# Four graph-attention layers on one core: order of the first loads, lead of the masks, engine of the evacuation and turns of the epilogue

**Trace summary.** One profiled execution on the slowest core, in us unless ns is written; L12 is line 12 of the kernel. 1 busy time (PEld: TensorE's weight loads), 2 busy tenths in 40 slices (PEclk: granted clock), 3 DMA queues, 4 the chain that ended last, 5 costly groups with the idle time before them and its releaser, 6 DMA issues.

```text
span 713.9 us, 20497 instructions
## 1 busy us (share of the span) xinstructions
PE 592.5 (83%) x8864; PEld 561.8 (79%) x8864; DVE 600.6 (84%) x1193; ACT 583.3 (82%) x664; POOL 58.6 (8%) x22
## 2 busy tenths in 40 slices
PE   3477988889698798989897798979897798989990
PEld 2477878779597698989897798979797798989890
DVE  2899998999969879888869789788869789898963
ACT  1788896896598898898799898888799898979870
POOL 0000003030100100202000100202000100202010
PEclk9799999999999999999999899999999899999995
DMA  5999999998761000000001010100001010100000
GB/s 129 411 408 408 358 339 369 328 367 287 261 184 31 1 28 6 31 3 28 5 2 31 2 31 2 31 2 26 7 2 31 2 31 2 45 3 17 2 17 17
DMA packets 40973, 76.51 MB, mean 107 GB/s; under 512 B 23088, under 2 KB 23088, under 8 KB 40880
## 3 DMA queue, kind: packets, MB, share of 16 engines
q1 hardware_dynamic: 40880, 75.18, 30.3%
HBM read 74.07 MB, written 1.09 MB: 105 GB/s over the span
## 4 chain that ended last, share of the span: by engine, by line
DVE 35%; PE 26%; ACT 16%; issue 10%; POOL 6%; DMA 4%; SPq 1%; POOLq 0%; DVEq 0%; ACTq 0%
PE ps L1019 21%; ACT steps L1112 14%; DVE edges L1442 7%; DVE edges L1431 7%; POOL small L679 6%; DVE mask L1269 5%; DVE sums L619 4%; DMA stage<-in_adjT_dram 4%; PE ps L1066 1%; DVE sums L635 1%; DVE small L656 1%; PE ps L921 1%; DVE sums L629 1%; PE ps L914 1%; DVE stage L1345 1%
## 5 line engine op out<-in xcount | busy, mean ns | idle before, releaser
L1019 PE MATMUL ps<-vals,edges 128*128 128x130 f16 x8192 | 530.1, 222 | 70.5 <-DVE edges L1431 29.8
L1019 PEld LDWEIGHTS ps<-vals,edges 128*128 128x128 fp8e4 x8192 | 500.5, 97 | 93.3 <-issue 31.5
L1112 ACT ACTIVATE steps<-srow,cols 128x1024 fp8e4<-128x1024 f32 x488 | 518.1, 1137 | 5.0 <-DVE edges L1442 5.0
L1431 DVE SCALAR_TENSOR_TENSOR edges<-steps,mask 128x512 uint32<-128x512 uint32 x256 | 175.5, 686 | 39.5 <-PE ps L1019 29.4
L1442 DVE TENSOR_TENSOR edges<-steps,mask 128x512 uint32<-128x512 uint32 x240 | 164.3, 685 | 11.6 <-PE ps L1019 10.9
L679 POOL TENSOR_TENSOR small<-small,halfneg 128x8 f32<-128x8 f32 x16 | 57.9, 3618 | 645.9 <-DVE small L672 645.9
L1269 DVE TENSOR_SCALAR mask<-mask 128x1024 uint8<-128x1024 int32 x82 | 55.7, 685 | 1.5 <-DMA mask<-in_adjT_dram 1.4
L619 DVE SCALAR_TENSOR_TENSOR sums<-ps,cols,sums 128x130 f32<-128x130 f32 x128 | 36.7, 343 | 2.2 <-ACT sums L607 2.2
L645 ACT ACTIVATE sums<-sums,pcur 128x512 f32<-128x512 f32 x16 | 11.7, 731 | 29.7 <-DVE sums L638 29.5
L1269 DVE TENSOR_SCALAR mask<-stage 128x1024 uint8<-128x1024 int32 x46 | 31.5, 686 | 5.1 <-DMA stage<-in_adjT_dram 5.0
L1084 ACT COPY proj<-ps 128x264 f32<-128x264 f32 x32 | 10.9, 378 | 26.4 <-PE ps L921 25.9
(11 more groups left out here) (84 smaller groups left out, 260.4 us busy)
## 6 DMA issues: line engine op xcount, KB each, us to landing
mask<-in_adjT_dram SPq DMA_DIRECT2D x82, 512.0 KB, 6.6
stage<-in_adjT_dram SPq DMA_DIRECT2D x46, 512.0 KB, 6.3
srow<-row_scratch SPq DMA_DIRECT2D x11, 512.0 KB, 4.8
x<-in_x_dram SPq DMA_DIRECT2D x4, 256.0 KB, 4.0
out_dram<-x SPq DMA_DIRECT2D x8, 128.0 KB, 2.1
row_scratch<-proj SPq DMA_DIRECT2D x11, 4.0 KB
wall<-in_W_dram SPq DMA_DIRECT2D x6, 16.0 KB, 2.1
sums<-in_a_dram SPq DMA_DIRECT2D x4, 0.5 KB, 2.0
```

Of the source, the lines that this page charges most:

```text
L1019: last = nc.tensor.matmul(sums, lhs, vals[:, t, part::2, :], start=t == 0 and b % 3 == 0, stop=t == NB - 1, skip_group_check=True)
L1112: last = nc.scalar.activation(m.steps[:, c % TRING, u, :], m.srow[:, g % 2, :], ACT.Relu, scale=-K, bias=d_column(g, last_layer)[:, t:t + ...
L1431: nc.vector.scalar_tensor_tensor(edges32[:, slot(g, c, 0, first)], steps32[:, tslot], EDGE_WORD, mask, ALU.bitwise_xor, ALU.bitwise_and).t ...
```

**Old kernel.**

- time, median of 3 runs: 717.0 us (714.15 to 718.77)
- the profiled execution: 715.71 us, span 713.9 us
- busy: DVE 600.6 us (84%), PE 592.5 us (83%), ACT 583.3 us (82%)
- mean granted TensorE clock: 0.955
- adjacency tile loads: 128 of 512 KB, median 6.3 to 6.6 us from issue to landing
- masks on DVE: 128, 685 to 686 ns each
- PSUM evacuation on DVE (layers 1 to 3): 36 copies, mean 510 ns (the row has two forms)

**Computes.**

```python
def _layernorm(x, axis=-1, eps=1e-05):
    m = jnp.mean(x, axis=axis, keepdims=True)
    v = jnp.var(x, axis=axis, keepdims=True)
    return (x - m) / jnp.sqrt(v + eps)
...
    def _L0_gnn_ref(h, adj, W, a):
        ...
        Wh = h @ W
        a1, a2 = (a[:F_OUT, 0], a[F_OUT:, 0])
        e = (Wh @ a1)[:, None] + (Wh @ a2)[None, :]
        e = jax.nn.leaky_relu(e, negative_slope=ALPHA)
        scores = jnp.where(adj > 0, e, jnp.float32(NEG_INF))
        attention = jax.nn.softmax(scores, axis=1)
        h_prime = attention @ Wh
        return jax.nn.elu(h_prime)
...
    x = _layernorm(x + _L0_gnn_ref(x, adj, L0_gnn_W, L0_gnn_a), axis=-1)
    x = _layernorm(x + _L1_gnn_ref(x, adj, L1_gnn_W, L1_gnn_a), axis=-1)
    x = _layernorm(x + _L2_gnn_ref(x, adj, L2_gnn_a), axis=-1)
    x = _layernorm(x + _L3_gnn_ref(x, adj, L3_gnn_W, L3_gnn_a), axis=-1)
    return x
```

**Change tried.** SyncE issues x first, then eight adjacency tiles, then the weights and score vectors of layers 1 to 3, then the other tiles. ACT's queue issues layer 0's weights and vector, which have a semaphore of their own. The score columns are computed for layer 0 alone before the projections, into another PSUM bank, and for the other layers after the square of the weights. DVE copies the transposed x of two groups before it waits for the weights. The lead of the masks grows from 10 tiles at turn 0 to 26 at turn 44, and all are made by turn 61 (before: from 10 to 8 over 60 turns); of the masks of a turn all but the last are made ahead of the steps. ACT evacuates the positive sums in every layer, behind its steps of turn 1, where DVE did so in layers 1 to 3. Several turns of the epilogue and of the set-up are moved by one or two.

```diff
@@ -48,8 +48,9 @@
 SRING = 3
 LENT = 7
 LENT_FIRST = 4
+LOADS_FIRST = 8
 EARLY_MASKS = (4, 5, 7)
-AHEAD_FIRST, AHEAD_LAST, MASKED_AT = 10, 8, WG * NC - 4
+AHEAD_FIRST, AHEAD_MOST, MOST_AT, MASKED_AT = 10, 26, 44, 61
 VT = 4
 NV = NB // VT
 EARLY = 24
@@ -72,14 +73,15 @@
 ACT_TILES = (2, 2, 1, 2)
 
 EVACUATE_AT = 1
-QUOTIENT_AT, EXP_AT, ELU_AT, SQUARE_AT, VARIANCE_AT, NORM_AT = 2, 5, 5, 8, 8, 10
+QUOTIENT_AT, EXP_AT, ELU_AT, SQUARE_AT, VARIANCE_AT, NORM_AT = 2, 6, 4, 8, 6, 8
 QUOTIENT_SOON, EXP_SOON, ELU_SOON, SQUARE_SOON, VARIANCE_SOON, NORM_SOON = 1, 3, 2.5, 4, 4, 5
-TRANSPOSE_AT, XT_AT, PROJECT_AT, PROJ_AT = 9, 14, 12, 15
-TRANSPOSE_SOON, XT_SOON, PROJECT_SOON, PROJ_SOON = 4, 7, 6, 9
-SPREAD_AT, SROW_AT = (1, 4), (3, 6)
+TRANSPOSE_AT, XT_AT, PROJECT_AT, PROJ_AT = 8, 13, 10, 15
+TRANSPOSE_SOON, XT_SOON, PROJECT_SOON, PROJ_SOON = 4, 7, 5, 9
+TRANSPOSE_FIRST_SOON, XT_FIRST_SOON, PROJECT_FIRST_SOON, PROJ_FIRST_SOON = 5, 8, 7, 10
+SPREAD_AT, SROW_AT = (0, 3), (4, 7)
 HSUM_AT, SUM_AT, TINY_AT = 12, 14, (NC - 2, 8, 8, 8)
 DMAX_AT, DMAX_SPREAD_AT, SHIFT_AT, V_AT, VALUES_AT, SPLIT_AT, LOW_AT = 9, 8, 11, 13, 13, 15, 15
-LATE_SHIFT_AT, LATE_V_AT, LATE_VALUES_AT, LATE_SPLIT_AT, LATE_LOW_AT = 9, 11, 11, (12, 13), (12, 13)
+LATE_SHIFT_AT, LATE_V_AT, LATE_VALUES_AT, LATE_SPLIT_AT, LATE_LOW_AT = 9, 10, 11, (12, 13), (12, 13)
 FACTORS_AT = 14
 
 
@@ -692,6 +694,7 @@
             return ctx.enter_context(nc.semaphore("f_" + name))
 
         x_loaded = [sem(f"x_loaded{n}") for n in range(XPARTS)]
+        w_first = sem("w_first")
         w_loaded = sem("w_loaded")
         adj_loaded = [sem(f"adj_loaded{n}") for n in range(SRING + LENT)]
         zeroed = sem("zeroed")
@@ -749,8 +752,8 @@
         ROW = 4
 
         flat_sums = m.sums[:].rearrange("p b n -> p (b n)")
-        wT = flat_sums[0:D, 0:3 * D].rearrange("p (n c) -> p n c", n=3)
-        avec = flat_sums[0:D, 4 * D:4 * D + 2 * L].rearrange("p (l n) -> p l n", l=L)
+        wT = m.srow[0:D, 1, 0:3 * D].rearrange("p (n c) -> p n c", n=3)
+        avec = m.srow[0:D, 1, 4 * D:4 * D + 2 * L].rearrange("p (l n) -> p l n", l=L)
         steps32 = m.steps[:].bitcast(U32)
         edges32 = m.edges[:].bitcast(U32)
         mask32 = m.mask[:].bitcast(U32).rearrange("p g t h n -> p g t (h n)")
@@ -784,7 +787,10 @@
         def masks_before(turn):
 
 
-            return min(WG * NB, turn * CT + AHEAD_FIRST - (AHEAD_FIRST - AHEAD_LAST) * turn // MASKED_AT)
+            most = MOST_AT * CT + AHEAD_MOST
+            if turn <= MOST_AT:
+                return AHEAD_FIRST + (most - AHEAD_FIRST) * turn // MOST_AT
+            return min(WG * NB, most + (WG * NB - most) * (turn - MOST_AT) // (MASKED_AT - MOST_AT))
 
         def values32(k, first):
 
@@ -852,6 +858,8 @@
                 return None if first else (WG - 1, TRANSPOSE_SOON, XT_SOON, PROJECT_SOON, PROJ_SOON)
             if last_layer:
                 return None
+            if first and g == WG - 1:
+                return g - 1, TRANSPOSE_FIRST_SOON, XT_FIRST_SOON, PROJECT_FIRST_SOON, PROJ_FIRST_SOON
             if g == WG - 1:
                 return g - 1, TRANSPOSE_SOON, XT_SOON, PROJECT_SOON, PROJ_SOON
             return g - 1, TRANSPOSE_AT, XT_AT, PROJECT_AT, PROJ_AT
@@ -859,22 +867,28 @@
         @block.sync
         def _(sp):
             adj_v = adjT.rearrange("(t p) (g i) -> g t p i", p=P, g=WG)
-            for n, l in enumerate((0, 1, 3)):
-                for u in range(2):
-                    sp.dma_start(m.wall[u * D:(u + 1) * D, l, H_COL:], ws[n]).then_inc(w_loaded, 16)
-                sp.dma_start(wT[:, n, :], wTs[n]).then_inc(w_loaded, 16)
-            for l in range(L):
-                sp.dma_start(avec[:, l, :], avecs[l]).then_inc(w_loaded, 16)
             x_v = x_in.rearrange("(n b p) f -> n p b f", p=P, n=XPARTS)
             for n in range(XPARTS):
                 b = NB // XPARTS
                 sp.dma_start(m.x[:, n * b:(n + 1) * b, :], x_v[n]).then_inc(x_loaded[n], 16)
-            for n in range(WG * NB):
+
+            def load(n):
                 slot, before = adj_slots[n]
                 if before >= 0:
                     sp.wait_ge(masked, before + 1)
                     sp.wait_ge(adj_loaded[slot], 16 * (loads_in_slot(n) - 1))
                 sp.dma_start(stage_of(n), adj_v[n // NB, n % NB]).then_inc(adj_loaded[slot], 16)
+
+            for n in range(LOADS_FIRST):
+                load(n)
+            for n, l in ((1, 1), (2, 3)):
+                for u in range(2):
+                    sp.dma_start(m.wall[u * D:(u + 1) * D, l, H_COL:], ws[n]).then_inc(w_loaded, 16)
+                sp.dma_start(wT[:, n, :], wTs[n]).then_inc(w_loaded, 16)
+            for l in range(1, L):
+                sp.dma_start(avec[:, l, :], avecs[l]).then_inc(w_loaded, 16)
+            for n in range(LOADS_FIRST, WG * NB):
+                load(n)
             for r in range(WG + 1, L * WG):
 
 
@@ -898,15 +912,15 @@
         @block.tensor
         def _(pe):
 
-            pe.wait_ge(w_loaded, 208)
             pe.wait_ge(ident_ready, 1)
-            for l in range(L):
+
+            def score_weights(l, col):
+
                 wt = m.ident[0:D, 0:D] if l == 2 else wT[:, (0, 1, None, 2)[l], :]
                 for u in range(2):
-                    last = nc.tensor.matmul(m.ps[u * D:(u + 1) * D, 0, 2 * l:2 * l + 2], wt, avec[:, l, :],
+                    last = nc.tensor.matmul(m.ps[u * D:(u + 1) * D, SETUP_BANK, col:col + 2], wt, avec[:, l, :],
                                             start=True, stop=True, skip_group_check=True)
-            last.then_inc(wa_in_psum, 1)
-            pe.wait_ge(wa_ready, 1)
+                return last
 
             def transposes(first_block, pairs, bank):
                 for n in range(pairs):
@@ -928,6 +942,11 @@
                 return nc.tensor.transpose(m.ps[:, bank, b * P:(b + 1) * P], col.to_broadcast([P, P]), m.ident[:])
 
             for v in range(G):
+                if v == G // 2:
+                    pe.wait_ge(w_first, 64)
+                    score_weights(0, 0).then_inc(wa_in_psum, 1)
+                if v == SETUP_BANK:
+                    pe.wait_ge(wa_ready, 1)
                 pe.wait_ge(x_loaded[v * XPARTS // G], 16)
                 transposes(v * GB, GB // 2, v).then_inc(i_xT_in_psum, 1)
             pe.wait_ge(w_ready, 1)
@@ -948,8 +967,11 @@
                 pe.wait_ge(wsquare_ready, 1)
                 pe.wait_ge(shift_ready, 1)
                 nc.tensor.matmul(m.ps[:, SETUP_BANK, P:P + (L - 1) * D], m.one[0:D, :].to_broadcast([D, P]),
-                                 w_squares.rearrange("p l n -> p (l n)"), start=True, stop=True, skip_group_check=True
-                                 ).then_inc(wsquare_in_psum, 1)
+                                 w_squares.rearrange("p l n -> p (l n)"), start=True, stop=True, skip_group_check=True)
+                pe.wait_ge(w_loaded, 144)
+                for l in range(1, L):
+                    last = score_weights(l, 3 * P + 2 * l)
+                last.then_inc(wsquare_in_psum, 1)
 
             def spread_next(g, half):
 
@@ -1113,14 +1135,16 @@
                                                 bias=d_column(g, last_layer)[:, t:t + 1], saturate=False)
                 last.then_inc(step_act, 1)
 
+            for u in range(2):
+                act.dma_start(m.wall[u * D:(u + 1) * D, 0, H_COL:], ws[0]).then_inc(w_first, 16)
+            act.dma_start(wT[:, 0, :], wTs[0]).then_inc(w_first, 16)
+            act.dma_start(avec[:, 0, :], avecs[0]).then_inc(w_first, 16)
             for n in range(0, G, 2):
                 act.wait_ge(i_xT_in_psum, n + 1)
                 nc.scalar.copy(xT_all[:, n * GB // 2 * P:(n + 1) * GB // 2 * P], m.ps[:, n, 0:GB // 2 * P]).then_inc(i_xT_ready[0], 1)
             for n in range(G):
                 act.wait_ge(i_proj_in_psum, n + 1)
                 copy_proj(n, n).then_inc(i_proj_ready, 1)
-            act.wait_ge(wa_ready, 1)
-            nc.scalar.activation(w_squares, m.wall[0:D, 1:L, H_COL:], ACT.Square, scale=D ** 0.5).then_inc(wsquare_ready, 1)
 
             def make_v(l, part, first):
 
@@ -1201,6 +1225,10 @@
                         if g == 0 and first:
                             if c == 0:
                                 split(l, 0, True)
+                                act.wait_ge(w_loaded, 144)
+                                act.wait_ge(wa_ready, 1)
+                                nc.scalar.activation(w_squares, m.wall[0:D, 1:L, H_COL:], ACT.Square, scale=D ** 0.5
+                                                     ).then_inc(wsquare_ready, 1)
                             if c < G // 2:
                                 for n in range(2 * c, 2 * c + 2):
                                     act.wait_ge(i_proj_ready, n + 1)
@@ -1213,8 +1241,8 @@
                             copy_srow(g, SROW_AT.index(c))
                         if g == 0 and not first and c % 2 == 0 and c // 2 + 1 < EARLY // VT:
```

(32 more changed lines are left out.)

**Predicted.** Three engines share the bound: VectorE, with full DMA engines, early in the first layer; PE, ACT and DVE close together later. 717 - 7 - 3 - 1 = 706 us, range 694 to 717.

**Outcome.** The kernel now needs 1.2% less time.

The change takes the kernel from 716.33 to 708.58 us (medians of 4 runs each, 706.95 to 712.1 after): ratio 0.9878, 95% interval 0.9835 to 0.9922. The profiled execution took 712.1 us (span 710.2), the longest of its four; a trace tells where its own time went, and the ratio tells how much a kernel gains.

A forecast was written before the change was run, and what follows sets the result against it.

The forecast's parts named there:

- the start: First loads: adjacency issued 8 us earlier, all on the path; less some bubble between later tiles, about 7 us gained.
- the masks: First layer: 12 us more of DVE paid in 44 turns, given back in the last 20; about 3 us gained.
- the evacuation: Later layers: 1.36 us of DVE work moves to ACT, twelve times; what DVE gains ACT loses.
- the turns: Later layers: the exponential one turn later takes away short ACT stalls; net 1 us gained, evacuation included.
- The strongest way to slower: ACT limits boundary groups: twelve evacuations cost 16 us, early masks' 12 us return only half; 732 us; slower 0.11.

**Why the prediction came out as it did.**

The forecast was 706 us, a gain of 11 us: 7 from the start, 3 from the masks, 1 from the evacuation and the turns together. The change measured 708.58 us, ratio 0.9878, inside the forecast range and in its direction. The main cause is the new order of the first loads. The terms behind the sum fared differently, and that the sum came near is partly luck: the 3 us of the masks were not found, and the evacuation gave more than its share of 1 us.

**The start is the main cause, and it was sized right.** The step was: x and the adjacency are issued some 8 us earlier, and all of this lies on the path; with a small loss behind the eighth tile it gives about 7 us. With the new order of the loads alone the kernel took 711.24 us against 718.91 (0.9910, 0.9877 to 0.9943), and with all of the change but this order 714.52 against 718.15 (0.9954, 0.9919 to 0.9989; this just touches the whole change's interval, 0.9835 to 0.9922). So the start is worth 0.8 to 0.9% of the time, 5.4 to 6.5 us, of the 1.2% that the whole change gains. The trace shows the size: transposes 7.9 us earlier, the first steps 6.9 us earlier (18.64 us against 25.56), first product 5.8 us earlier. On the way from the steps to the product ACT waits 0.41 us for the later weights, and DVE 0.20, 0.90 and 0.60 us for mask tiles.

**The lead of the masks gave nothing that was measured.** The step was: 12 us of mask making are paid early and given back in the last 20 turns, with 3 us left over. With loads and masks the kernel took 711.31 us (0.9903), the same as with the loads alone (0.9910) within their intervals; the means of the two sets of runs differ by 0.2 us, uncertain by 2.2. The price was right in kind: in the traces, with the masks the third group was finished 7.0 us later than with the loads alone, in a stage (120 to 140 us) where DVE is busy 19.90 of 20 us and the DMA moves 407 GB/s. The last group then took 47.48 us instead of 50.95 before, 3.5 us given back and not more than was paid. The weakest point of this comparison is the trace with the loads alone, which is that kernel's longest execution. "DMA: Bandwidth & Descriptors" in the Trainium skill (Specifications) names 435 GB/s as the fabric's ceiling and about 358 GB/s as the HBM limit of a core; the traces here hold 407 to 408 GB/s for 40 us and more, above the second and near the first, so the measurement decides. With the early masks the loads ran at 402 to 408 GB/s from 40 to 140 us, where before the change they ran at 326 to 408.

**The turns were underrated, on both sides.** The step "the exponential one turn later takes away short ACT stalls; net 1 us" failed. ACT's stalls at the exponential did shrink, from 29.5 to 14.6 us in total, but that was the evacuation's doing: with the new turns and the evacuation on DVE they were 33.8 us, and with the old turns and the evacuation on ACT 12.3. Against the same change with exponential and ELU both at turn 5 the stalls were 2.6 us less (14.6 for 17.2). The price was on the other side: DVE's ELU moved to turn 4 while ACT makes the exponential behind its steps of turn 6, so in the last group DVE stood still 1.90 us and PE 2.59 us behind it, and that group took 34.5 us instead of 30.3. With both back at turn 5, and all else as in the change, the kernel took 705.34 us (0.9840), all four runs below all four of the change (at most 706.56 us against at least 706.95), and its trace kept the 11 us gained by the end of the first layer where the change lost 6.7 of them. The intervals of 0.9840 and 0.9878 overlap, so the 3 us between them are not proved by the times alone, and the two traces, one kernel's shortest execution and the other's longest, make the difference look larger than it is. The lengths of single groups are the evidence: the last group took 34.3 us as well in a second kernel with the new turns and the evacuation on ACT, that with the old order of the loads, and a group in layer 2 took 36.4 to 37.3 us in all three kernels with the turns 6 and 4 against 33.9 to 34.5 in the five with turn 5. What the prediction had not counted at all is that the turns gain in the first layer: with loads and masks the first layer's end came 2.8 us earlier than before, and with the turns added 11.0; with the evacuation on ACT as well it was 5.5 and 10.8. ACT's wait for the spread row scores fell from 13.1 to 0.4 us, its wait of 11.6 us for the projections went, and PE's wait for the normalised x fell from 8.1 to 2.5 us. The two sides nearly cancel: with the new turns and the old evacuation the kernel took 713.37 us (0.9924), no better than without them.

**The evacuation was called neutral and is a small gain.** The step was: DVE waits for PE at the boundary anyway, so what DVE gains ACT loses. The first half does not stand in the trace: before the change DVE waited for PE ahead of its evacuations only 2.8 us in all. With loads, masks and evacuation but the old turns the kernel took 707.77 us (0.9876) against 711.31 without the evacuation. The intervals of the two ratios overlap, but the runs themselves, on one chip, differ by 3.7 us in the mean, uncertain by 2.2. In the trace the groups behind the first layer finished 5.5 us earlier than before at first and 8.1 us at the end, where without the evacuation on ACT it stayed 2.8 us. The strongest way to slower, twelve evacuations costing ACT 16 us, did not happen, and the two traces show where ACT had the time: it copies for 15 us more (1.15 us for three banks, where DVE took 1.36), and its stalls at the exponential fall from 30.4 to 12.3 us.

What stays open: which of the set-up turns gains how much in the first layer, and the split of the later loss among exponential, ELU and variance, were not tried one by one; in layers 1 and 2 the trace of the change shows no wait of DVE for the exponential, so how the turns 6 and 4 cost time there is not seen; and single executions of one kernel differ by 5 us or more (709.45 to 715.27 with the loads alone), so splits of 2 or 3 us within a kernel rest on traces of single executions.

**What to carry to other kernels.**

Issue first what the first computation needs, and put its small parameters on another engine's queue: 8 us earlier at the first transposes were still 5.8 us at the first product and 5.4 to 6.5 at the end. When two engines exchange a step by turns, the turn numbers are each engine's own, and the producer's place in its order counts: an operation that comes behind two more turns of work on the producer is late for a consumer that now asks for it sooner, and the stall only changes sides. Look at such constants stage by stage, since in single traces the same set gained 8 us in one layer and lost as much in the others. A move to another engine pays where that engine stands still at that point: ACT took 15 us of copies and lost 18 us of stalls.

**What the runs showed of the hardware.**

GpSimd's power of 128 x 8 elements takes from 1.64 to 6.17 us in one and the same execution. Two rows of the timeline after, the first in the first layer, the second at the end, when DVE waits for it:

```profile
100.30 6.17 POOL L681 TENSOR_TENSOR small<-small,halfneg 128x8 f32<-128x8 f32 x1 [98.83 <-DVE small L674]
...
699.46 1.64 POOL L681 TENSOR_TENSOR small<-small,halfneg 128x8 f32<-128x8 f32 x1 [27.15 <-DVE small L674]
```

"GPSIMD Engine Reference" in the Trainium skill (Specifications) says that GpSimd shares its SBUF interfaces with VectorE, with contention with some of VectorE's instructions. The rows agree with that (DVE busy 18.46 of 20 us around the first, idle at the second), but no run here changed only DVE's load.

The granted TensorE clock was 0.50, the lower of its two levels (1.2 GHz), between 20 and 30 us after the change, where PE had been busy 4.49 of the 10 us before. The first 32 products took 3.62 us there, 113 ns each, while near the end, at a clock of 1.00, 224 took 13.06 us, 58 ns each. DVE was busy all of the 4 us from 26 to 30 us and PE 3.77 of them, so what the low clock cost there is not shown.
